# Three loops written out, the first norm moved, one quotient on another engine, and a combine that adds by transfer

### What is the reference?

```python
norm(x) = (x - mean(x)) / sqrt(var(x) + 1e-5)
# 1: causal softmax attention, 16 heads of 16
q, k, v = split(x @ W_qkv + b_qkv); y = softmax(mask(q @ k.T / 4)) @ v; y @ W_proj + b_proj
# 2: a dense layer
x @ weight.T + (x.reshape(.., 4, 64).sum(-2)) @ disha
# 3: linear attention (16 heads of 64) and an FFN of 1024, each with its residual
Q, K = elu(x1 @ Wq) + 1, elu(x1 @ Wk) + 1           # x1 = norm(x) * g1 + be1
num  = Q . cumsum(K V);  den = max(Q . cumsum(K), 1e-6)
h = h + (num / den) @ Wo;   h = h + gelu(norm(h) * g2 + be2 @ Wf1) @ Wf2
# 4: mixture of 8 experts, top 2 of a token, at most CAP tokens for each expert
gelu(rows @ W1[e] + b1[e]) @ W2[e] + b2[e], weighted by the gates and summed for each token
```

### What does the change do?

The loops over turns become Python loops, so that each turn's instructions stand in the program once (`turns`, `groups` and the sync engine's loop). The head norm of the first batch moves into the block that loads the weights. In the linear layer the first score of a group comes ahead of the transposes of the group before it, and the last of a group's quotients is computed by VectorE with one instruction where ScalarE took four. The experts' next weights are loaded one step later in a turn. x3 is written to the output tensor itself; `combine` adds the normalized rows of seven groups (0, 2, ... 12) onto it with an accumulating transfer from GpSimd's queue, and those of the other nine by VectorE as before; it has three layer norms in turn, not two.

```diff
+BY_TRANSFER = tuple(range(0, 13, 2))
+BY_VECTOR = tuple(g for g in range(N // P // 4) if g not in BY_TRANSFER)
...
-    x3_dram = nc.dram_tensor("x3_scratch", (N, D), F32).ap()
+    x3_dram = out_rows
...
# softmax_layer, the block that loads the weights: VectorE, GpSimd, ScalarE
+                dve.wait_ge(x_loaded, 16)
+                for j in range(TT):
+                    last = nc.vector.bn_stats(ln_h.stats[:, j, :], x_in[:, j, :])
+                chain_h.mark(last)
+                ln_h.sum_first(dve, 0, chain_h)
+                ln_h.sum_second(dve, 0, chain_h)
+                ln_h.sum_third(dve, 0, chain_h)
                 dve.wait_ge(load, 16 * (8 + 8 * HB))
...
+                    if h2 == 0:
+                        ln_h.power(pool, 0, 0)
+                        ln_h.wait_power(pool, 0, 0)
+
+            @block.scalar
+            def _(act):
+                ln_h.wait_power(act, 0, 0)
+                for j in range(TT):
+                    last = ln_h.apply(j, x_in[:, j, :], x_in[:, j, :])
+                    if j % 2 == 1:
+                        last.then_inc(head_norm, 1)
+                act.wait_ge(head_norm, TT // 2)
...
# softmax_layer, turns
-            with eng.Fori(1, B - 1) as b:
+            for b in range(1, B - 1):
                 turn(b, GU_TURN, RU_TURN, True, True)
...
-                with sp.Fori(1, B - 2) as b:
+                for b in range(1, B - 2):
...
                 def before():
-                    for i in range(4):
-                        head_apply(0, i)
...
                 def before():
-                    ln_h.power(pool, 0, 0)
...
                 def before():
-                    head_statistics(0, range(TT))
-                    summed(ln_h, 0, chain_h)
...
# linear layer
-            with eng.Fori(0, B - 1) as t:
+            for t in range(B - 1):
                 group(t * 2 + 1, t, 1, units_group, False, False)
                 group(t * 2 + 2, t + 1, 0, units_group, False, False)
...
                 def turn_o(g, U, j):
+                    if j == G4 - 1:
+                        NUM.wait_evacuated(pe, g, NCH - 2)
                     NUM.wait_evacuated(pe, g, j * NG + NG - 1)
...
+                    G.wait_evacuated(pe, g, U["QK"] + NP + 3)
+                    score(g, 0)
                     if not first:
                         turn_last(g, g - 1, U)
 
                     for u in range(U["QK"] + NQK - R, U["QK"] + NQK):
                         G.wait_evacuated(pe, g, u)
-                    score(g, 0)
...
                             for n in range(2, NG):
-                                divide(g, (j + 1) * NG + n)
+                                if (j + 1) * NG + n < NCH - 1:
+                                    divide(g, (j + 1) * NG + n)
...
                         den_chain.mark(nc.vector.reciprocal(den[:, n % 2, 1, :], den[:, n % 2, 0, :]))
+                        if n == NCH - 1:
+                            den_chain.wait(dve, g)
+                            nc.vector.tensor_tensor(
+                                o[:, j % 2, g4 * 4 * DH1:(g4 + 1) * 4 * DH1].rearrange(
+                                    "p (h d) -> p h d", d=DH1),
+                                num[:, :, 0:DH1],
+                                den[:, n % 2, 1, :].rearrange("p (h a) -> p h a", a=1).broadcast_to(
+                                    [P, 4, DH1]), ALU.mult).then_inc(NUM.evacuated[NUM.slot(n)], 1)
...
# experts
-            with eng.Fori(0, TURN - 1) as i:
+            for i in range(TURN - 1):
                 turn(i, splits(True), True)
...
-                        if q % NGR == 0 and (e2 == 0 or more):
+                        if q % NGR == 1 and (e2 == 0 or more):
...
-                for g in range(HELD):
-                    sp.dma_start(held[:, g, :, :].rearrange("p j d -> p (j d)"), xv[g]
+                for k in range(HELD):
+                    sp.dma_start(held[:, k, :, :].rearrange("p j d -> p (j d)"), xv[BY_VECTOR[k]]
                                  ).then_inc(x3_held, 16)
...
# combine
-    LNS, LOADS = 2, 4
-    LAG = 1
+    LNS, LOADS = 3, 4
...
                     sp.dma_start(flat(y[:, g, :, :]), sv[g]).then_inc(y_loaded[g % LOADS], 16)
-                    if g >= HELD:
-                        if g - HELD >= LNS:
-                            sp.wait_ge(x3_loaded[g % LNS], 16 * ((g - HELD) // LNS))
-                        sp.dma_start(flat(x3[:, g - HELD, :, :]), xv[g]
-                                     ).then_inc(x3_loaded[g % LNS], 16)
+                for k in range(HELD, len(BY_VECTOR)):
+                    sp.dma_start(flat(x3[:, k - HELD, :, :]), xv[BY_VECTOR[k]]).then_inc(x3_loaded, 16)
...
+                def add(g):
+                    pool.wait_ge(normed, g + 1)
+                    nc.gpsimd.dma_start(ov[g], flat(y[:, g, :, :]), accum_op=ALU.add).then_inc(added, 16)
+
                 for g in range(NG):
                     lns[g % LNS].power(pool, 0, g // LNS)
+                    if g - 1 in BY_TRANSFER:
+                        add(g - 1)
...
                 for g in range(NG):
                     dve.wait_ge(y_loaded[g % LOADS], 16 * (g // LOADS + 1))
+                    if g >= LNS:
+                        dve.wait_ge(normed, g - LNS + 1)
                     lns[g % LNS].variance(dve, 0, g // LNS, chain, lambda j: y[:, g, j, :])
-                    if g >= LAG:
-                        finish(g - LAG)
-                for g in range(NG - LAG, NG):
-                    finish(g)
+                    if g - 1 in BY_VECTOR:
+                        finish(g - 1)
+                finish(NG - 1)
```

More of the change, by code:

```diff
@@ L156, in build @@
         sb("e_weights_place", [P, NW, HALF])
-        experts(nc, ident, rows_dram, raw, raw_loaded, W1, b1, W2, b2, sums_dram, x3_dram, held)
-        combine(nc, minus_half, sums_dram, x3_dram, held, out_rows)
+        x3_loaded = whole.enter_context(nc.semaphore("x3_loaded"))
+        experts(nc, ident, rows_dram, raw, raw_loaded, W1, b1, W2, b2, sums_dram, x3_dram, held, x3_loaded)
+        combine(nc, minus_half, sums_dram, x3_dram, held, x3_loaded, out_rows)
 def load_weights(sp, W1, W2, e, raw, raw_loaded):
@@ L358, in softmax_layer @@
         x_loaded = sem("a_x_loaded")
+        head_norm = sem("a_head_norm_applied")
+        chain_h = Chain(sem, "a_head_chain", 3)
+        ln_h = LayerNorm(nc, ctx, sem, "a_ln_head", TT, 1, minus_half, on_act=True)
         w_raw = x_res[:, :, :].rearrange("p j d -> p (j d)")[:, 0:CD * 2 * D].rearrange(
@@ L502, in softmax_layer @@
         split_hi, split_done = sem("a_split_high"), sem("a_split_done")
-        head_norm = sem("a_head_norm_applied")
         tail_norm = sem("a_second_norm_applied")
@@ L518, in cuts @@
             return k // NSEG * len(CUT) + CUT.index(k % NSEG) + 1
-        chain_h = Chain(sem, "a_head_chain", 3)
         chain_t = Chain(sem, "a_tail_chain", 3 * 3)
-        ln_h = LayerNorm(nc, ctx, sem, "a_ln_head", TT, 1, minus_half, on_act=True)
         ln_t = LayerNorm(nc, ctx, sem, "a_ln_tail", TT, 3, minus_half, on_act=True)
@@ L2178, in _, with experts @@
                     locate(NGR - 1, step)
-def experts(nc, ident, rows_dram, raw, raw_loaded, W1, b1, W2, b2, sums_dram, x3_dram, held):
+def experts(nc, ident, rows_dram, raw, raw_loaded, W1, b1, W2, b2, sums_dram, x3_dram, held,
+            x3_held):
     MH = HE // P
@@ L2258, in experts @@
         y_gone = sem("e_y_gone")
-        x3_held = sem("e_x3_held")
         assert NQ % RING == 0
@@ L2567, in _, with combine @@
                 turns(dve, turn)
-def combine(nc, minus_half, sums_dram, x3_dram, held, out_rows):
+def combine(nc, minus_half, sums_dram, x3_dram, held, x3_loaded, out_rows):
     NG = N // P // G4
-    LNS, LOADS = 2, 4
-    LAG = 1
+    LNS, LOADS = 3, 4
     with ExitStack() as ctx:
@@ L2582, in combine @@
         y = sb("f_y", [P, NG, G4, D])
-        x3 = sb("f_x3", [P, NG - HELD, G4, D])
+        x3 = sb("f_x3", [P, len(BY_VECTOR) - HELD, G4, D])
         y_loaded = [sem(f"f_y_loaded{i}") for i in range(LOADS)]
-        x3_loaded = [sem(f"f_x3_loaded{i}") for i in range(LNS)]
         normed = sem("f_normed")
@@ L2588, in combine @@
         stored = sem("f_stored")
+        added = sem("f_added")
         chain = Chain(sem, "f_dve_chain", 3 * NG)
-        lns = [LayerNorm(nc, ctx, sem, f"f_ln{i}", G4, NG // LNS, minus_half, on_act=True)
+        lns = [LayerNorm(nc, ctx, sem, f"f_ln{i}", G4, NG, minus_half, on_act=True)
                for i in range(LNS)]
@@ L2604, in _ @@
                     sp.dma_start(flat(y[:, g, :, :]), sv[g]).then_inc(y_loaded[g % LOADS], 16)
-                    if g >= HELD:
-                        if g - HELD >= LNS:
-                            sp.wait_ge(x3_loaded[g % LNS], 16 * ((g - HELD) // LNS))
-                        sp.dma_start(flat(x3[:, g - HELD, :, :]), xv[g]
-                                     ).then_inc(x3_loaded[g % LNS], 16)
+                for k in range(HELD, len(BY_VECTOR)):
```

(22 more changed lines are left out.)

### What did one profiled run look like?

One profiled execution on the slowest core, in us unless ns is written; L12 is line 12 of the kernel. 1 busy time (PEld: TensorE's weight loads), 2 busy tenths in 40 slices (PEclk: granted clock), 3 DMA queues, 4 the chain that ended last, 5 costly groups with the idle time before them and its releaser, 6 DMA issues. The chain is left out here.

```text
span 4468.1 us, 79789 instructions
## 1 busy us (share of the span) xinstructions
PE 4017.5 (90%) x27380; PEld 3085.7 (69%) x27380; DVE 2763.2 (62%) x8043; ACT 2138.8 (48%) x4071; POOL 1192.7 (27%) x1097
## 2 busy tenths in 40 slices
PE   4999999999996599999999999999999599999992
PEld 2444444434443488888888888888888499999992
DVE  4777877887882555555565556565565355656555
ACT  1565666666664445445454544445454233333333
POOL 3233343343332411111111111111111123333334
PEclk8898999999997799999999999999999799999996
DMA  3543433443430200000000000000000133333336
GB/s 69 90 92 63 82 87 63 82 89 61 73 77 20 76 15 25 16 25 25 24 20 17 16 20 17 15 19 19 19 18 30 33 73 65 65 62 72 61 65 213
DMA packets 177542, 231.47 MB, mean 52 GB/s; under 512 B 27404, under 2 KB 152683, under 8 KB 177120
## 3 DMA queue, kind: packets, MB, share of 16 engines
q1 hardware_dynamic: 149088, 189.53, 18.0%
q0 software_dynamic: 25728, 28.03, 4.1%
q10 hardware_dynamic: 2304, 8.39, 0.5%
HBM read 94.30 MB, written 87.05 MB: 41 GB/s over the span
## 5 line engine op out<-in xcount | busy, mean ns | idle before, releaser
L812 ACT ACTIVATE probs<-a_scores 128x1024 f32<-128x1024 f32 (+3 forms) x768 | 615.4, 812 | 371.7 <-PE a_scores L716 366.4
L973 DVE CUSTOM_DVE_ANT_0 a_scores<-a_scores,mask 128x384 f32<-128x384 f32 (+3 forms) x1024 | 481.5, 514 | 119.5 <-PE a_scores L702 113.7
L716 PEld LDWEIGHTS a_scores<-q_st,k_st 50*128 50x128 f32 x1536 | 150.5, 193 | 408.8 <-issue 277.1
L1706 ACT ACTIVATE l_o<-l_num,l_den 128x64 f32<-128x64 f32 x1024 | 238.5, 317 | 358.1 <-DVE l_den L2097 358.0
L269 POOL TENSOR_TENSOR l_ln_rstd<-l_ln_ve,minus_half 128x4 f32<-128x4 f32 x80 | 84.1, 1051 | 1143.7 <-DVE l_ln_ve L242 1143.5
L716 PE MATMUL a_scores<-q_st,k_st 50*128 50x512 f32 (+3 forms) x1536 | 353.0, 457 | 33.1 <-issue 25.3
L976 DVE TENSOR_REDUCE mx<-a_scores 128x2 f32<-128x1024 f32 x256 | 310.7, 1223 | 114.1 <-PE a_scores L702 112.3
L736 PE MATMUL a_out<-probs,v_aug 128*32 128x512 f32 (+3 forms) x3072 | 349.3, 529 | 1.9 <-POOL probs L905 1.8
L702 PE MATMUL a_scores<-k_st,q_st 48*128 48x512 f32 (+3 forms) x1536 | 308.9, 400 | 46.6 <-ACT probs L812 28.7
L905 POOL TENSOR_SCALAR_AFFINE_SELECT probs<-probs 128x512 f32<-128x512 f32 x256 | 163.2, 639 | 559.7 <-ACT probs L812 556.2
L2386 PE MATMUL e_out<-e_weights_hi,e_hT_hi 128*128 128x256 f32 x1088 | 303.9, 279 | 0.0
(11 more groups left out here) (266 smaller groups left out, 10525.4 us busy)
## 6 DMA issues: line engine op xcount, KB each, us to landing
q_st<-parts SPq DMA_DIRECT2D x192, 128.0 KB, 4.5
k_st<-parts SPq DMA_DIRECT2D x192, 128.0 KB, 6.2
expert_rows_scratch<-empty_row SPq DMA_DIRECT2D x34, 520.0 KB, 9.8
l_x<-x_scratch SPq DMA_DIRECT2D x32, 512.0 KB, 3.9
e_weights<-in_L_ffn_W_dram SPq DMA_DIRECT2D x16, 1024.0 KB, 7.2
e_rows<-expert_rows_scratch SPq DMA_DIRECT2D x24, 390.0 KB, 3.4
e_rows<-expert_rows_scratch SPq DMA_DIRECT2D x16, 520.0 KB, 4.6
x_in<-in_L_attn_x_dram SPq DMA_DIRECT2D x8, 1024.0 KB, 5.9
```

Of the source, the lines that this page charges most:

```text
L716: last = nc.tensor.matmul(psum_r[:, R.slot(u), h2, 0:w], k_st[rows, 2 * hg + pair, i * P:(i + 1) * P], q_st[rows, 2 * hg + pair, q0:q0 + w ...
L812: nc.scalar.activation(probs[:, k % 3, 2 * pair:2 * pair + 2, 0:w], psum_r[:, R.slot(u), :, 0:w], ACT.Exp).then_inc(R.evacuated[R.slot(u)], 1)
L973: last = nc.vector.tensor_tensor_reduce(s, s, mask[:, HALF - w:HALF], 1.0, LEAST, ALU.add, ALU.max, out[:, h2, :])
L1706: last = nc.scalar.activation(o[:, j % 2, head:head + DH1], psum_n[:, NUM.slot(n), h * DV:h * DV + DH1], ACT.Copy, scale=den[:, n % 2, 1, ...
```

### How fast was the old version?

| | |
|---|---|
| time, median of 3 runs | 4475.75 us (4474.23 to 4476.74) |
| the profiled execution: its own time, its span | 4469.85 us, 4468.1 us |
| busy: PE, PEld, DVE, ACT, POOL | 4017.5, 3085.7, 2763.2, 2138.8, 1192.7 us |
| mean granted clock of TensorE, share of full speed | 0.949 |
| instructions | 79,789 |
| instruction queues of the page | 4.13 MB and 1.39 MB |
| HBM read, written | 94.30 MB, 87.05 MB |

### What was predicted before the run?

TensorE was taken to set the pace in all three layers, with the combine running without it. Savings 25.3 + 10.1 + 15 + 15 + 8 + 9.7 = 83.1 us from 4475.75 gave about 4393 us, between 4355 and 4438.

### Did it help?

The kernel now needs 2.6% less time.

The changed kernel takes 4353.42 us (median of four runs, 4350.02 to 4372.2) against 4474.99 us for the kernel before in the same comparison; the ratio is 0.9736, with a 95% interval of 0.9708 to 0.9765.

What follows compares the result with a forecast made beforehand.

Steps and rivals of the forecast that it cites:

- TensorE stands at each jump: Written-out loops end TensorE's waits at jumps: 25.3 us over five in the softmax layer, 10.1 over six in the linear layer.
- the rival that straight code starves for instructions: All engines: a 7.2 us stall in each of some 23 turns, 166 us lost, 4558 us; slower by over 0.2%: chance 0.06.
- The clock behind a jump: Softmax layer: 6.8 us of clock lost behind a jump, at most 34 us over five; 15 us counted as saved.
- The reservation that the clock also falls without a jump: Clock dips may come without a jump, so only 15 us of at most 34 were counted.
- The first norm, moved ahead: Start of the kernel: the first layer norm moves into the block waiting for the weights, saving 9.7 us.
- The last quotient on VectorE: Linear layer: the last quotient leaves ScalarE for VectorE, saving 15 us of 23.4 us over 16 waits.
- The first score ahead of the transposes: Linear layer: the last transposes' work hides the 13.4 us wait on the keys; 8 us counted as saved.
- The experts, left out of the sum: Experts: their three jumps were called too small to carry the sum; nothing was counted.
- The combine, counted as nothing: Combine: saves seven loads, but its chain still closes once in two groups, every 7.94 us; nothing was counted.

### Why was the prediction right in its direction and its main cause, and short in its size?

The main cause of the measured gain of 121.6 us (4474.99 to 4353.42 us) is the written-out loops, about half of it, and among them the softmax layer's. Written out alone in the kernel before, the three loops brought 53.7 us (4467.52 to 4413.81 us); with all three put back the changed kernel kept only 45 us of its gain (4464.17 to 4419.09 us). In the softmax layer, from its first to its last product, they account for 39.8 us, the mean of three traces with the loop against five without it. The forecast of 83.1 us saved had this cause and its mechanism; what it left out or sized wrongly lies in the linear layer, the experts and the combine.

- **TensorE stands at each jump, and in straight code it does not.** The jump is the one back at the end of a loop turn. Forecast: 25.3 us in the softmax layer, 10.1 us in the linear layer. Measured: 23.4 us less idle time in the softmax layer; the linear layer, from its first value product to the last product of its FFN, is 9.9 us shorter when only the loops are written out, and 7.1 us when all the other edits are in. No wait of that kind over 1.0 us came up elsewhere in TensorE's list of waits: the rival that straight code starves for instructions, with a stall like the 7.2 us at the linear layer's entry in each of some 23 turns, did not come about. The Trainium skill, "Runtime: NRT & Kernel Launch", section "Instruction fetch mechanics", says that instructions are fetched ahead in sequence and that a taken branch to code outside what is held stops the engine for a fetch; the traces agree in that TensorE stands for 5 us at a jump in the softmax layer and not at the same place of straight code; that it waits there for a fetch they do not show.
- **The clock behind a jump.** Forecast: 15 us of at most 34. Measured: 16.4 us, as the difference in TensorE's busy time for the same matmuls. The nearness is partly luck, as the 15 was a choice and not worked out, and the 34 is too high: of the 6.8 us of clock lost behind one jump about 2 us fall into the 5 us in which TensorE stands (the clock is 0.64 over a window of 5 us in which it was busy for 0.51 us), and the sum had counted these as a wait already. What is left is some 4.7 us a jump, 23 us for five. The reservation that the clock also falls without a jump was right: it does so in the traces without the loop, and the changed kernel took 4350 us at a mean granted clock of 0.964 and 4372 us at 0.957.
- **The first norm, moved ahead.** The first layer norm went into the block that waits for the weights. Forecast 9.7 us, the whole wait for it; measured 6.8 us, by the start of the first score (70.4 to 63.6 us): a wait of 3.8 us stays at its place, now put down to the queue of SP.
- **The last quotient on VectorE: mis-sized.** Forecast 15 us of a wait of 23.4 us for ScalarE's quotients. The wait is 15.1 us after, and the stretches of the linear layer give 8.1 us, by subtraction. The sum gave the last quotient most of the wait; after the change the wait still ends with a quotient of ScalarE, 1.0 us a group where 1.5 us stood.
- **The first score ahead of the transposes: mis-sized.** Forecast 8 us of a wait of 13.4 us on the keys. With this order alone undone the same stretch of the linear layer grew by 20.4 us, 15.7 us of it idle time and more than the wait that was read: the waits that came back were 14.0 us on the score itself, 3.1 us ahead of the transposes and 2.2 us at the entry. This term and the quotient's together were forecast at 23 us and measured at 28.5 us, 21.8 us of it idle time; the split was wrong.
- **The experts, left out of the sum: the step that failed.** The forecast looked at the experts' jumps alone, "too small to carry the sum", and passed over the weight request that moved by one step. The experts' stretch fell by 15.2 us (813.6 to 798.4 us). With the request alone put back it was 807.9 us, and TensorE's wait for the experts' rows 31.1 us instead of 22.1 us: the second group of rows no longer queues behind 2 MB of weights. With the loops put back and the new order kept the stretch was 808.3 us: 4.7 us of standing at two jumps, and the same matmuls busy for 799.0 us instead of 793.9 us. With the loops alone written out in the kernel before it was 805.7 us. Each of the two edits is thus worth 5 to 10 us here, depending on whether the other is in.
- **The combine, counted as nothing: wrong by 5 us.** The forecast read a chain that closes once in two groups, from an add of VectorE through statistics, power and normalization to an add, every 7.94 us, and saw nothing to gain in it. The chain was read right, but one of its members was taken at its length under contention: GpSimd's product needs 0.20 us, and took 1.19 us beside VectorE's add. With one add of each pair gone the chain closes every 6.96 us, not 7.94, and the stage takes 82 us, not 87. With the combine of before put back into the changed kernel it took 87.3 us.

By stages the gain is 6.8 + 39.8 + 38.4 + 15.2 + 5.1 = 105.3 us, with the mean of the traces for the softmax layer and the undisturbed 1971.7 us for the linear layer (2010.1 before). The forecast was 83.1 us; what it lacks is the experts, the combine and the size of the linear layer's order. The other 16 us up to the measured 121.6 are not assigned to an edit: 5 us of them are that the traced execution of the kernel before took 4469.85 us and not 4474.99 us, the rest is of the size by which the runs of one kernel differ with the granted clock, and the interval of the ratio reaches from 105 to 131 us.

### What carries over to other kernels?

A wait put down to "issue" that comes once in a loop turn is the price of the jump here; where TensorE bounds the stage, read it times the turns, and look for a stretch at the lower clock behind it, which followed each 5 us jump of the softmax layer and none of the linear layer's 1.8 us or less. Look at every edit's place in its queue, also one that seems to be housekeeping: a 2 MB request moved by one step behind a small one was worth 5 to 10 us, as much as the quotient that went to another engine in the linear layer's loop (8.1 us). And take the length of a chain's member from a place where it runs alone: what it takes beside another engine's work may be what the change removes.

### What did the runs show of the hardware?

A jump cost TensorE 4.9 to 5.2 us in the softmax layer, 1.4 to 1.8 us in the linear layer and 2.2 to 2.4 us in the experts. In the windows at the softmax layer's jumps the transfer share is about 1.0, in the linear layer it is 0.06 on average and in the experts 0.34; that a fetch of instructions waits behind the data transfers would fit this, but was not tried.

After 5 us of standing the granted clock stayed at half (1.2 GHz) for some 10 to 30 us although TensorE was busy again, in one case 5.00 of 5.00 us in three windows in a row. The clock also fell with TensorE at work: in 20 us of the changed kernel it was busy for 19.07 us at a mean granted clock of 0.68. Behind the linear layer's jumps it did not fall: from 1600 to 3300 us of the kernel before it is 1.00 in every window of 100 us.

GpSimd's product of 128 x 4 numbers was held to the end of VectorE's add of two operands in SBUF, 1.19 us instead of 0.20, while VectorE's statistics beside it did not lengthen it. The Trainium skill, "SBUF — State Buffer", section "SBUF: two separate sides", describes a pair of ports that the two engines share as an exclusive lock, held for a whole instruction when VectorE has two inputs in SBUF; the trace agrees.
